# First attention's scores: the high-query times low-key products as two 64-row passes on separate row groups

## What was changed

The products high query times high key and low query times high key stay one 128-row pass for each half of the keys. The product high query times low key becomes a 64-row pass: for the first half of the keys on partitions 0 to 63, for the second on 64 to 127. The product low query times low key is dropped. A new buffer `a0_q2` (at the address of `xhat`, which is not in use there) holds the high queries once more on the half of the partitions where `a0_q` has the low ones. Placing a piece takes three copies for the queries in place of two; the low keys are copied for the first half of the keys only. The order of the passes goes from high, low, high, low to high, high, low, low.

```diff
@@ buffers @@
+        named = ExitStack()
+        a0_q2 = named.enter_context(nc.sbuf_tensor("a0_q2", [P, SEQ], F32R))
+        named.close()
@@ a0_pe @@
+        SIDES = (UPPER, LOWER)
-                        pe.wait_ge(S["a0_kl_copied"], 64 * h + (32 if s == 0 else 64))
+                        pe.wait_ge(S["a0_kl_copied"], 32 * h + (16 if s == 0 else 32))
                     pe.wait_ge(S["a0_exped"], from0(g - 1))
+                    queries = slice(q * P, (q + 1) * P)
                     for half in range(2):
                         k = slice(half * BANK, (half + 1) * BANK)
-                        queries = a0_q[b][:, q * P:(q + 1) * P]
-                        pe.matmul(ps_s[:, s % 2, half, :], queries, a0_kh[b][:, k], start=True, stop=False)
-                        ins = pe.matmul(ps_s[:, s % 2, half, :], queries, a0_kl[b][:, k], start=False, stop=True)
+                        pe.matmul(ps_s[:, s % 2, half, :], a0_q[b][:, queries], a0_kh[b][:, k], start=True, stop=False)
+                    for half, side in enumerate(SIDES):
+                        k = slice(half * BANK, (half + 1) * BANK)
+                        q_hi = a0_q2 if half == b else a0_q[b]
+                        ins = pe.matmul(ps_s[:, s % 2, half, :], q_hi[side, queries], a0_kl[b][side, k],
+                                        start=False, stop=True)
                     ins.then_inc(S["a0_scores"], 1)
@@ a0_place_qk @@
+            m = h * 4 + i
             sp.wait_ge(S["a0_split_lo"], split)
-            sp.dma_start(q[UPPER], kh[UPPER]).then_inc(S["a0_q_copied"], 16)
-            sp.dma_start(q[LOWER], kl[UPPER]).then_inc(S["a0_q_copied"], 16)
-            sp.wait_ge(S["a0_q_copied"], m * 32 + 32)
+            sp.dma_start(q2[SIDES[b]], kh[UPPER]).then_inc(S["a0_q_copied"], 16)
+            sp.dma_start(q[SIDES[1 - b]], kh[UPPER]).then_inc(S["a0_q_copied"], 16)
+            sp.dma_start(q[SIDES[b]], kl[UPPER]).then_inc(S["a0_q_copied"], 16)
+            sp.wait_ge(S["a0_q_copied"], m * 48 + 48)
             sp.sem_inc(S["waited"], 1)
             if not (isinstance(m, int) and m == 0):
                 sp.wait_ge(S["a0_kh_copied"], m * 16)
-                sp.wait_ge(S["a0_kl_copied"], m * 16)
             sp.dma_start(kh[UPPER], kh[LOWER]).then_inc(S["a0_kh_copied"], 16)
-            sp.dma_start(kl[UPPER], kl[LOWER]).then_inc(S["a0_kl_copied"], 16)
+            if half == 0:
+                if not (isinstance(m, int) and m == 0):
+                    sp.wait_ge(S["a0_kl_copied"], h * 32 + i // 2 * 16)
+                sp.dma_start(kl[UPPER], kl[LOWER]).then_inc(S["a0_kl_copied"], 16)
```

More of the change, by code:

```diff
@@ L919, in f0_load_early, with a0_place_qk @@
                 sp.dma_start(f0_w1_raw[:, e, :], t["ffn0_w1"][:, e, :]).then_inc(S["f0_w1_loaded"], 16)
-        def a0_place_qk(sp, m, split, piece):
+        def a0_place_qk(sp, h, i, split, piece):
             _, b, half = piece
             cols = slice(half * BANK, (half + 1) * BANK)
-            kh, kl, q = (a[b][:, cols].bitcast(F32) for a in (a0_kh, a0_kl, a0_q))
+            kh, kl, q, q2 = (a[:, cols].bitcast(F32) for a in (a0_kh[b], a0_kl[b], a0_q[b], a0_q2))
+            m = h * 4 + i
             sp.wait_ge(S["a0_split_lo"], split)
-            sp.dma_start(q[UPPER], kh[UPPER]).then_inc(S["a0_q_copied"], 16)
-            sp.dma_start(q[LOWER], kl[UPPER]).then_inc(S["a0_q_copied"], 16)
-            sp.wait_ge(S["a0_q_copied"], m * 32 + 32)
+            sp.dma_start(q2[SIDES[b]], kh[UPPER]).then_inc(S["a0_q_copied"], 16)
+            sp.dma_start(q[SIDES[1 - b]], kh[UPPER]).then_inc(S["a0_q_copied"], 16)
+            sp.dma_start(q[SIDES[b]], kl[UPPER]).then_inc(S["a0_q_copied"], 16)
+            sp.wait_ge(S["a0_q_copied"], m * 48 + 48)
             sp.sem_inc(S["waited"], 1)
@@ L932, in a0_place_qk @@
                 sp.wait_ge(S["a0_kh_copied"], m * 16)
-                sp.wait_ge(S["a0_kl_copied"], m * 16)
             sp.dma_start(kh[UPPER], kh[LOWER]).then_inc(S["a0_kh_copied"], 16)
-            sp.dma_start(kl[UPPER], kl[LOWER]).then_inc(S["a0_kl_copied"], 16)
+            if half == 0:
+                if not (isinstance(m, int) and m == 0):
+                    sp.wait_ge(S["a0_kl_copied"], h * 32 + i // 2 * 16)
+                sp.dma_start(kl[UPPER], kl[LOWER]).then_inc(S["a0_kl_copied"], 16)
         def a0_sp(sp):
             for i, s in enumerate(A0_NEXT):
-                a0_place_qk(sp, i, i + 1, A0_PIECES[0][s])
+                a0_place_qk(sp, 0, i, i + 1, A0_PIECES[0][s])
             f0_load_small(sp)
@@ L951, in body @@
                         continue
-                    a0_place_qk(sp, h * 4 + (len(A0_NEXT) + i), a0_splits(p, j, s, last), A0_PIECES[j][s])
+                    a0_place_qk(sp, h, len(A0_NEXT) + i, a0_splits(p, j, s, last), A0_PIECES[j][s])
                     if isinstance(p, int) and p == 0 and j == 1 and i == 1:
```

## The program it belongs to

```python
qkv = (X @ W_qkv).reshape(b, s, h, d, 3)           # b 2, s 1024, h 16, d 64
q, k, v = (qkv[..., 0], qkv[..., 1], qkv[..., 2])
scores = jnp.einsum('bqhd,bkhd->bhqk', q, k) / d ** 0.5
weights = jax.nn.softmax(scores, axis=-1)
attn = jnp.einsum('bhqk,bkhd->bqhd', weights, v)
return attn.reshape(b, s, h * d) @ W_out
```

## Baseline

| what | value |
| --- | --- |
| time, median of 3 | 1970.92 us (1968.98 to 1975.0) |
| the profiled execution's own time, its span | 1974.12 us, 1972.3 us |
| first and last start of a score pass (L665) | 33.2 and 831.0 us |
| busy share: TensorE, VectorE, ScalarE, GpSimd | 93%, 78%, 69%, 60% |
| TensorE idle before L665 in the span, by the page | 28.0 us, of it 24.6 us for the copy of `a_kh` |
| copies of the query and key parts, issue to landing | 64 each, 2.2 to 2.4 us |
| granted TensorE clock, mean | 0.976 of full |

### Its profile

One profiled execution on the slowest core, in us unless ns is written; L12 is line 12 of the kernel. 1 busy time (PEld: TensorE's weight loads), 2 busy tenths in 40 slices (PEclk: granted clock), 3 DMA queues, 4 the chain that ended last, 5 costly groups with the idle time before them and its releaser, 6 DMA issues.

```text
span 1972.3 us, 36445 instructions
## 1 busy us (share of the span) xinstructions
PE 1825.8 (93%) x11162; PEld 1556.0 (79%) x11162; DVE 1543.3 (78%) x2642; ACT 1364.7 (69%) x2770; POOL 1188.9 (60%) x1480
## 2 busy tenths in 40 slices
PE   4979999999999999976887999999999999999787
PEld 3868888878888888865675788888888888888666
DVE  5958998978989898973367877777777777777764
ACT  3857888877878787832465777777777777777555
POOL 4535555554656465634555877777777777778621
PEclk9989999999999999988999999999999999999899
DMA  2292121221121123012211000000000000100000
GB/s 69 50 86 50 45 48 45 51 47 47 46 50 46 45 48 94 22 54 86 67 56 33 4 1 12 0 11 0 11 0 11 0 11 0 67 1 1 1 11 11
DMA packets 68531, 65.95 MB, mean 33 GB/s; under 512 B 27712, under 2 KB 47040, under 8 KB 68128
## 3 DMA queue, kind: packets, MB, share of 16 engines
q1 hardware_dynamic: 65888, 59.02, 13.4%
q0 software_dynamic: 2496, 5.15, 0.7%
HBM read 21.33 MB, written 9.25 MB: 16 GB/s over the span
## 4 chain that ended last, share of the span: by engine, by line
PE 77%; DVE 8%; issue 5%; ACT 4%; SPq 2%; POOL 2%; DMA 1%; another core or an unknown queue 1%; DVEq 0%; ACTq 0%; POOLq 0%
PE ps_t L633 7%; PE ps_o L643 6%; PE ps_s L665 5%; PE ps_s L666 5%; PE ps_o L644 5%; PE ps_s L1838 5%; PE ps_s L1836 5%; PE ps_s L1837 5%; PE ps_t L1894 3%; PE ps_o L1910 3%; PE ps_o L1912 3%; PE ps_o L1911 3%; DVE a_negmax L2042 2%; PE ps_t L1324 2%; PE ps_m L622 1%
## 5 line engine op out<-in xcount | busy, mean ns | idle before, releaser
L815 DVE TENSOR_REDUCE a_negmax<-ps_s 128x1 f32<-128x1024 f32 x256 | 313.3, 1224 | 68.5 <-PE ps_s L666 54.9
L2042 DVE TENSOR_REDUCE a_negmax<-ps_s 128x1 f32<-128x1024 f32 x256 | 312.5, 1221 | 63.7 <-PE ps_s L1838 60.3
L746 ACT ACTIVATE a_pth<-ps_t 128x512 fp32r<-128x512 f32 x512 | 278.9, 601 | 114.1 <-PE ps_t L633 114.1
L1968 ACT ACTIVATE a_p<-ps_s,a_negmax 128x1024 f32<-128x1024 f32 x256 | 286.6, 1120 | 98.1 <-DVE a_negmax L2042 98.0
L801 DVE TENSOR_TENSOR a_ptl<-ps_t,a_pth 128x512 fp32r<-128x512 f32 x512 | 327.8, 682 | 6.6 <-ACT a_pth L746 6.5
L881 POOL TENSOR_TENSOR a_rsum<-a_sum,minus_one 128x1 f32<-128x1 f32 x256 | 141.1, 551 | 311.7 <-ACT a_p L776 308.8
L885 POOL TENSOR_SCALAR a_p<-a_p,a_rsum 128x1024 f32<-128x1024 f32 x256 | 289.6, 1131 | 53.4 <-POOL a_rsum L881 53.4
L2139 POOL TENSOR_TENSOR a_p<-a_p 128x1024 f32<-128x1024 f32 x128 | 307.4, 2401 | 10.7
L776 ACT ACTIVATE a_p<-ps_s,a_negmax 128x1024 f32<-128x1024 f32 x256 | 289.0, 1129 | 13.8 <-DVE a_negmax L815 13.8
L665 PE MATMUL ps_s<-a_kh,a_q 128*128 128x512 f32 x512 | 202.9, 396 | 28.0 <-DMA a_kh<-a_kh 24.6
L633 PEld LDWEIGHTS ps_t<-ident_r,a_pr 128*128 128x128 f32 x2048 | 201.3, 140 | 29.9 <-issue 2.7
(11 more groups left out here) (303 smaller groups left out, 4141.3 us busy)
## 6 DMA issues: line engine op xcount, KB each, us to landing
a_q<-a_kh SPq DMA_DIRECT2D x64, 128.0 KB, 2.2
a_q<-a_kl SPq DMA_DIRECT2D x64, 128.0 KB, 2.4
a_kh<-a_kh SPq DMA_DIRECT2D x64, 128.0 KB, 2.2
a_kl<-a_kl SPq DMA_DIRECT2D x64, 128.0 KB, 2.3
a_w_raw<-in_l_w SPq DMA_DIRECT2D x8, 384.0 KB
f_xs_rows<-f_zero SPq DMA_DIRECT2D x4, 736.0 KB, 16.7
f_raw<-in_ffn_w SPq DMA_DIRECT2D x2, 1408.0 KB, 8.4
f_xs<-f_xs_rows SPq DMA_DIRECT2D x2, 1235.0 KB
```

What stands on the lines that cost most here:

```text
L815: dve.tensor_reduce(a0_negmax[:, s % 4:s % 4 + 1], ps_s[:, s % 2, :, :], AX.XY, ALU.max, negate=True)\
L2042: dve.tensor_reduce(a1_negmax[:, s % 2, m:m + 1], ps_s[:, m, :, :], AX.XY, ALU.max, negate=True)\
```

## A guess before measuring

TensorE was taken to bound the first attention: 0.23 us saved in each of 256 slots gives 59 us, VectorE limits this to at most about 40, forecast 28, hence 1943 us, range 1918 to 2015.

## Measured

The kernel now needs 1.8% more time.

The changed kernel takes 2006.63 us (median of 8 runs, 2004.79 to 2009.47), the kernel before 1972.53 us beside it (8 runs): ratio 1.0176, 95% interval 1.0165 to 1.0187. It is slower by 34.1 us.

A forecast was written before the change was run, and what follows sets the result against it.

The forecast's parts named there:

- TensorE bounds the stage: First attention, 280 to 430 us: TensorE busy 149.28 of 150 us, a narrow bound with VectorE busy 136.45 us.
- The two 64-row passes run side by side and save 0.23 us a slot: First attention's score passes: on separate row groups and PSUM banks they overlap, saving 59 us of TensorE over 256 slots.
- The likeliest case: First attention: the 64-row passes overlap, VectorE then limits the gain; 28 us faster, 1943 us, chance 0.5 of faster.
- the way to the other side: Score passes: two array emptyings a slot cost 0.32 against 0.23 us; 23 us later, near 1994 us; slower had chance 0.34.
- The case of fully exposed loads: Score passes at the height changes: weight loads have to wait too and are exposed, ending near 2050 us.
- VectorE would cap the gain at about 40 us: First attention: VectorE needs 2.59 us a plain slot against TensorE's 2.54, so at most about 40 us come back.
- The added copies of the queries cost nothing: Placing pieces in the first attention: the added query copies ride on a queue already finishing ahead of most heads.

## Afterwards

### Why the prediction was wrong

The forecast was 1943 us, 28 us faster; measured were 2006.63 us, 34.1 us slower. That this lies within the stated 1918 to 2015 us is owed to a range that reached far to the slow side, not to the case that the forecast held likeliest.

**Main cause, measured.** TensorE pays about 0.20 us each time a pass follows one of another height (128 rows or 64): the pass behind adds 0.43 us to the chain of waits where it added 0.23. The change puts two such places in each of 256 slots (a slot is one tile of 128 queries against 1024 keys), up to 0.40 us, and gets back 0.23 us by running two 64-row passes side by side. Two kernels that run the same instructions, with both low-key passes 64 rows high on the same rows, showed it: with the height changing twice in a slot 2069.45 us, with four times 2159.31 us; the order of the passes alone (all 128 rows high) took 1976.52 us against 1975.68 before. From two to four changes costs 89.9 us, 0.18 us for each of the 512 more.

**TensorE bounds the stage; right.** In the attention, between 280 and 430 us, it was busy for 149.28 of 150 us before and for 149.91 after, and the last score pass moved from 831.3 to 864.7 us, which is the whole difference of the two spans but for 1.6 us.

**The two 64-row passes run side by side and save 0.23 us a slot; right.** The second starts 3 ns after the first. A kernel with the same two changes of height and both low-key passes on the same rows took 2069.45 us, 59 us more than the changed one would on that chip (1975.68 x 1.0176 = 2010.5 us), 0.23 us a slot. The Trainium skill (TensorE: Matmul & The Clock Gate, The mechanism) says that passes in distinct row groups overlap, their starts about 4 ns apart; the trace agrees, with 3 ns.

**The likeliest case had nothing for the change of height; this is the step that failed.** The forecast of a gain counted the saved 0.23 us a slot and put the cost of going to 64-row passes and back at nothing; that cost stood only in the way to the other side, with all that is slower at a chance of 0.34. It should have been a term of the sum. Already at the 0.16 us that the forecast's other case gave each change (a pass lasts 0.39 us and the next starts after 0.23), two of them are more than 0.23. Measured were 0.18 to 0.20 us each.

**The size given for the other side; the direction right, the term too small.** It had 0.16 us for each change, by the array emptying before the next pass starts, and 23 us in all (1994 us). The trace divides the cost in another way. The pass behind a change starts 0.10 us later than usual (0.33 us after the one ahead in place of 0.23), 0.07 us before the modelled end of the one ahead, and not behind it. Its weight load starts with it and not a pass ahead, it lasts 498 ns in place of 390, and where a pass of its own height on the same rows follows, that one starts after 0.34 us, another 0.10 us late. Whether the load waits for the array to empty or for something else, no run here separates. The case of fully exposed loads stood near 2050 us with no sum, too much.

**From the slot to the total.** By the chain a slot gives 0.88 us for the scores plus 0.20 for what follows, against 0.92: 0.16 us, 41 us for 256 slots. Measured are 34.1. The starts of the passes in the two traces close this. The ordinary slot (the median, by the kind of work behind the scores) grew by 0.15 us where transposes follow (131 slots) and by 0.17 to 0.18 us where other work does (123 slots), 41 us in all. But slots of the kernel before had slack: what they took above these medians was 31.2 us in sum, and 23.3 us after. That leaves 33.1 us of the 34.1. TensorE's idle time over the stage is a part of it, 22.2 us before and 19.3 after.

The Trainium skill (TensorEngine Tiling (Array Packing), Key Properties) says that a change of the tiling mode, not of the tile alone, drains TensorE. The trace agrees in the cost: about 0.20 us for each change of height, and none between two 64-row passes on different rows, which start 3 ns apart. That the array is empty at a change, no row shows.

**VectorE would cap the gain at about 40 us; never tested,** since TensorE became slower and not faster. VectorE's waits for the scores grew from 41.6 us to 62.2 us.

**The added copies of the queries cost nothing; right but for 0.6 us.** TensorE's waits for the key copies were 24.6 us before and 25.2 us after: the first score pass starts at 33.8 us in place of 33.2.

### What to carry to other kernels

Two 64-row passes on separate halves of the rows do run side by side, but the way into another height and the way back cost 0.36 to 0.40 us together in this stream of 512-column passes, against 0.23 us saved by a pair. A visit to the other height has to hold at least two pairs to pay (2 x 0.23 against 0.40; an estimate, not tried as a gain). The kernel with the pair issued twice bears it out: four 64-row passes as two pairs added 0.66 us and the work behind them 0.20, together 0.86, where four 128-row passes take 0.92. So gather such passes, or leave them at full height. Before packing small passes into a stream of full ones, count the changes of height and put a price on each: here a pass's length less the distance to the next start (0.39 - 0.23 = 0.16 us) was the right order, and 0.18 to 0.20 us was measured.

### What the runs showed of the hardware that was not expected

- Weight loads don't run ahead across a change of height. The load unit sat idle for 0.35 us ahead of the 64-row load and for 0.25 to 0.37 us on the way back, and the load then started together with its pass, while ahead of a 128-row score pass behind other 128-row work the load starts 0.23 us before it.
- The cost is nearly the same both ways and for different work behind: 0.43 against 0.23 us for a 512-column pass, 0.32 against 0.12 for a 256-column pass, 0.82 against 0.64 for eight transposes.
- By starts, half of the cost lies ahead of the pass behind the change (0.33 us after the one ahead in place of 0.23) and half behind it (0.34 in place of 0.23, where a second pass on the same rows follows).
- Two passes of 64 rows on separate halves of the rows start 3 ns apart (median of 256 slots) and last 498 ns each; their two loads start at the same 509.4 us and last 182 to 183 ns.
